# Gated attention and mixture of experts: projections without a set-up stage, a filled seam, and a last stage in 16 pieces

## The chip, the cores and the metric

One core of a Trainium2 chip runs the whole program in one launch. The metric is the device time of that launch in microseconds; the kernel before takes 1281.25 us (median of three runs, 1280.02 to 1283.17).

## The reference

Inputs are x (2 batches, 2048 tokens, 256 channels), the attention's weights and 32 routed plus 2 shared experts, all in f32. What is computed, shortened:

```python
x0 = layernorm(x)                                 # per token
xn = x0 / max(norm(x0) / 16, EPS) * g
uv = silu(xn @ uv_w.T)                            # 1152 columns: u 512, v 512, base 128
q, k = rope(base * gamma[0] + beta[0]), rope(base * gamma[1] + beta[1])
kernel = square(relu((q @ k.T + w_rel[j - i]) / sqrt(128)))    # 2048 x 2048 per batch
h = x0 * res_scale + (u * (kernel @ v)) @ o_w.T
x = x + layernorm(h)
xf = layernorm(x)                                 # 4096 tokens
scores = sigmoid(xf @ gate.T)                     # 32 experts in 8 groups: 4 groups, then 6 experts
y = sum of 6 weighted experts + shared experts    # expert: (silu(xf @ g.T) * (xf @ u.T)) @ d.T
return x + layernorm(y)
```

## The kernel before, in words

The 4096 tokens are eight blocks of 512 (TB = 4 tiles of 128), four blocks (NBB) a batch. Products in full precision are made of three matmuls over pairs of rounded values (`product`, lines 25 to 27: high by high, high by low, low by high); ScalarE makes the high part (a copy that rounds), VectorE the low part (a subtraction).

Stages, in order:

1. Set-up (lines 160 to 227), a block of its own with a barrier behind it: SP loads all weights and constants, ScalarE rounds uv_w, o_w and the gate, VectorE makes their low halves.
2. For each batch, projections of four blocks: `turn_block` transposes normalised x on TensorE (8 transposes into banks 6 and 7), `project_block` makes nine groups of six matmuls (four tiles of v, one of base, four of u) over six banks. ScalarE takes each with a silu. VectorE has the statistics (`block_stats`, L999), the normalising (L1009), the low halves (`split_x` L1021, `split_v` L1027, L1055, L1058) and the rotation of q (L1047 to L1051); GpSimd computes norm factors (L422 to L430) and rotates k (L439 to L443). Block n+1 is normalised while block n is projected.
3. For each batch, attention over 64 pairs (query block, key tile): `scores` (three matmuls, two pairs ahead), ScalarE with relu, square and copy (L816, L819, L822), VectorE with the low half (L1074), `accumulate_values` (twelve matmuls into banks 0 to 3). Between the tiles lie the finishing of the block before: `gate`, `split_gated`, `project_output`, `post_sum`, `post_norm`, and its routing, whose rows GpSimd scatters to DRAM (L475).
4. After batch 0's attention, its last block is finished alone: gate, split, output projection, sums and norms (`tail_sums`, `tail_norms`), and then batch 1 begins.
5. Shared experts and the last routing, the routed experts in units of 384 rows, and a last stage (from L1653): for each of the eight blocks SP loads six expert rows a token (3 MB, three buffers), TensorE sums four of them by a product with the identity (L1705), VectorE adds two and the shared result (L1739 to L1744) and takes statistics, GpSimd the factors, ScalarE normalises (L1715), VectorE adds the residual (L1756) and ScalarE stores the block (L1721).

The order of each engine's work is written out by hand; semaphores tie the engines, and every engine runs its list in order. SP's list is a list of DMA issues with waits in between, so a load behind a wait starts no earlier than that wait ends.

## Time and profile before

| what | value |
|---|---|
| median of three runs | 1281.25 us |
| the profiled execution's own time | 1280.64 us |
| its span | 1278.6 us |
| TensorE busy | 1110.8 us (87%) |
| VectorE busy | 766.4 us (60%) |
| ScalarE busy | 763.7 us (60%) |
| GpSimd busy | 597.6 us (47%) |
| mean granted clock | 0.953 |

A busy share is a mean over stages that have different limits, so the windows of the trace are read stage by stage. The granted clock is a share of 2.4 GHz: 0.5 is the lower level, 1.2 GHz, and 1.00 the full one. Idle time of an engine costs only where another waits for it at the end of the chain.

### The profile page before, as it was taken

How to read it: one execution, taken by the hardware profiler on the slowest of the kernel's cores; microseconds unless marked ns; L12 is line 12 of the kernel's file. 1: busy time of each engine (PE TensorE's matmuls, PEld its weight loads, DVE VectorE, ACT ScalarE, POOL GpSimd, SP SyncE). 2: the span in 40 equal slices, each digit the busy share in tenths (PEclk: the TensorE clock that was granted, in tenths of full speed). 3: DMA queues.
4: the chain of work that ended last, by engine and by line, in shares of the span. 5: the costliest groups of instructions: out<-in, count | busy, mean ns of one | idle time of the engine just before them, and what ended most of it. 6: DMA issues, size and time to landing. Idle time of an engine off the chain costs nothing. (4 is left out here: it accounts for less than half of the span.)

```text
span 1278.6 us, 21640 instructions
## 1 busy us (share of the span) xinstructions
PE 1110.8 (87%) x5802; PEld 926.0 (72%) x5802; DVE 766.4 (60%) x1982; ACT 763.7 (60%) x1502; POOL 597.6 (47%) x668
## 2 busy tenths in 40 slices
PE   0877999998976869999998998949999999998484
PEld 0656888886865647787877877739999999998231
DVE  2763144464647652455545575538888888887285
ACT  1645555655434645647554647529999999998022
POOL 1642001124335750535352457616777777777153
PEclk9978999999997989999999999969999999999698
DMA  4236311013123349223232254349999999996795
GB/s 130 83 129 223 109 34 33 34 35 125 42 70 95 111 173 313 99 75 111 80 110 80 80 193 141 109 140 321 315 317 326 320 319 321 327 323 218 311 417 204
DMA packets 79358, 223.56 MB, mean 175 GB/s; under 512 B 13474, under 2 KB 35362, under 8 KB 76706
## 3 DMA queue, kind: packets, MB, share of 16 engines
q1 hardware_dynamic: 53186, 147.29, 34.7%
q0 software_dynamic: 20736, 62.94, 12.9%
q10 hardware_dynamic: 5376, 12.58, 2.5%
q8 instruction: 31, 0.51, 0.2%
q14 instruction: 29, 0.24, 0.1%
HBM read 143.08 MB, written 96.89 MB: 188 GB/s over the span
## 5 line engine op out<-in xcount | busy, mean ns | idle before, releaser
L1479 POOL DMA_INDIRECT y_scratch<-y_out,y_index x240 | 236.7, 986 | 111.3 <-ACT y_out L1581 61.2
L1074 DVE TENSOR_TENSOR s_pairs<-s_f,s_pairs 128x512 fp32r<-128x512 f32 x128 | 88.5, 692 | 243.9 <-ACT s_pairs L822 243.7
L475 POOL DMA_INDIRECT rows_scratch<-token_rows,row_index x168 | 173.3, 1031 | 106.5 <-DVE row_index L1196 58.5
L25 PE MATMUL bank<-s_pairs,v_hi 128*128 128x512 f32 x512 | 208.3, 407 | 13.6 <-DVE s_pairs L1074 8.8
L27 PE MATMUL bank<-s_pairs,v_lo 128*128 128x512 f32 x512 | 203.9, 398 | 0.0
L26 PE MATMUL bank<-s_pairs,v_hi 128*128 128x512 f32 x512 | 203.6, 398 | 0.0
L816 ACT ACTIVATE s_f<-bank,last_bias 128x512 f32<-128x512 f32 x120 | 82.7, 689 | 194.9 <-PE bank L27 194.9
L25 PEld LDWEIGHTS bank<-s_pairs,v_hi 128*128 128x128 f32 x512 | 97.0, 189 | 40.4 <-issue 14.2
L25 PE MATMUL bank<-uT_hi,w_up_hi 128*128 128x384 f32 x320 | 116.2, 363 | 2.9 <-DVE w_up_lo L1621 2.1
L27 PEld LDWEIGHTS bank<-s_pairs,v_lo 128*128 128x128 f32 x512 | 97.6, 191 | 24.2
L26 PEld LDWEIGHTS bank<-s_pairs,v_hi 128*128 128x128 f32 x512 | 97.4, 190 | 21.6
L1581 ACT ACTIVATE y_out<-bank,y_weight 128x256 f32<-128x256 f32 x240 | 96.5, 473 | 21.0 <-PE bank L27 18.2
L27 PE MATMUL bank<-uT_hi,w_up_lo 128*128 128x384 f32 x320 | 108.4, 339 | 0.0
L26 PE MATMUL bank<-uT_lo,w_up_hi 128*128 128x384 f32 x320 | 108.2, 338 | 0.0
L1603 DVE TENSOR_TENSOR uT_lo<-bank,uT_hi 128x384 fp32r<-128x384 f32 x162 | 82.5, 550 | 15.3 <-ACT uT_hi L1556 15.2
L449 POOL TENSOR_SCALAR mv<-mv 128x2 f32<-128x2 f32 x16 | 3.8, 236 | 173.2 <-DVE mv L1093 172.8
L819 ACT ACTIVATE s_f<-s_f 128x512 f32<-128x512 f32 x128 | 80.9, 632 | 4.1
L822 ACT ACTIVATE s_pairs<-s_f 128x512 fp32r<-128x512 f32 x128 | 80.9, 632 | 4.1
L1705 PE MATMUL bank<-y_in,ident 128*128 128x512 f32 x128 | 58.4, 613 | 27.3 <-DMA y_in<-y_scratch 27.3
L1508 PE MATMUL bank<-ident,x_rows 128*128 128x128 f32 x486 | 67.6, 276 | 15.4 <-DMA x_rows<-rows_scratch 15.4
L1556 ACT ACTIVATE uT_hi<-bank 128x384 fp32r<-128x384 f32 x162 | 71.2, 499 | 9.7 <-PE bank L1508 9.6
L25 PE MATMUL bank<-w_down_hi,unit_pair_hi 128*128 128x256 f32 x240 | 67.6, 282 | 2.4 <-DVE unit_pair_lo L1636 2.4
(269 smaller groups left out, 2768.4 us busy)
## 6 DMA issues: line engine op xcount, KB each, us to landing
x_rows<-rows_scratch SPq DMA_DIRECT2D x81, 480.0 KB
w_raw<-in_expert_w SPq DMA_DIRECT2D x81, 384.0 KB
y_in<-y_scratch SPq DMA_DIRECT2D x8, 3072.0 KB, 17.6
rows_scratch<-in_fill_rows SPq DMA_DIRECT2D x32, 480.0 KB, 14.6
u_scratch<-u_blk ACTq DMA_DIRECT2D x8, 1024.0 KB, 3.9
u_blk<-u_scratch SPq DMA_DIRECT2D x8, 1024.0 KB, 4.9
x_res<-in_x SPq DMA_DIRECT2D x8, 512.0 KB, 3.9
x_scratch<-x_res SPq DMA_DIRECT2D x8, 512.0 KB, 2.9
```

The source lines that it names most:

```text
L25: pe.matmul(out, w[0], x[0], start=first, stop=False)
L26: pe.matmul(out, w[0], x[1], start=False, stop=False)
L27: return pe.matmul(out, w[1], x[0], start=False, stop=last)
L475: pool.indirect_dma_start(rows_dram, bass.IndirectOffsetOnAxis(ap=row_index[slot(B)][:, t, c:c + 1], axis=0), token_rows[slot(B)][:, t, :] ...
L816: act.activation(s, bank[4 + j % 2][:], ACT.Relu, bias=last_bias[:], scale=SCORE_SCALE).then_inc(Z["scores_taken"], 1)
L819: act.activation(s, s, ACT.Square).then_inc(Z["squared"], 1)
L822: act.activation(s_hi[j % 2], s, ACT.Copy).then_inc(Z["s_hi_ready"], 1)
L1074: dve.tensor_tensor(s_lo[j % 2], s_f32[:, j % 2, :], s_hi[j % 2].bitcast(F32), ALU.subtract).then_inc(Z["s_lo_ready"], 1)
L1479: pool.indirect_dma_start(y_dram, bass.IndirectOffsetOnAxis(ap=y_index[k][:, t:t + 1], axis=0), y_out[k][:, t, :], None).then_inc(M[scatte ...
L1556: act.activation(uT[k % 2][0][:, c, :], bank[4 + c][:, 0:N_UNIT], ACT.Copy).then_inc(M["x_hi"], 1)
L1581: act.activation(y_out[k][:, t, :], bank[6 + t // 2][:, t % 2 * D:(t % 2 + 1) * D], ACT.Copy, scale=y_weight[k][:, t:t + 1]).then_inc(M["y ...
L1603: dve.tensor_tensor(uT[k % 2][1][:, c, :], bank[4 + c][:, 0:N_UNIT], uT[k % 2][0][:, c, :].bitcast(F32), ALU.subtract).then_inc(M["x_lo"], 1)
```

## The change

- The set-up block and its barrier go. Its loads are issued in the main block: x's block 0 first, then eight small constants, block 1, the rope tables, blocks 2 and 3, o_w, twelve more small ones; ScalarE issues the load of uv_w. uv_w is rounded and split ahead of the first projection; o_w and the gate within the first attention (key tiles 4 and 5 of block 0).
- x is normalised two blocks ahead. Four homes for x (`x_home`: x_in, x_alt, x_res or x_in again, and the memory of s_f32) and two for its transpose (`xT_home`: s_pairs and the first half of each pair) make room for it. Mean and rstd are kept in arrays over all tiles, without the two copies.
- Transposes go to banks 4 and 5 and come after the third group; the projections run over four banks (0 to 3).
- GpSimd no longer rotates k. `rotate` on VectorE does q and k in ten instructions. Rounding and splitting q and k of block n comes within block n+1, for the last block within attention (key tile 2).
- Attention waits tile by tile for the keys and values that it uses, not for all projections of the batch.
- Between the batches TensorE transposes the first block of batch 1 at once, does three groups, then the output projection of batch 0's last block, and goes on; VectorE gates and splits beside it, takes the sums (`post_sum`) within the next three blocks of projections and the norms (`post_norm`) in attention at key tiles 1 and 3. x1 of that block is stored then.
- The last stage works on 16 half blocks (HT = 2 tiles), with six buffers of 1.5 MB, three `total` buffers, one bank a piece, and the residual of piece m-2 added after the sum of piece m.

The core of the diff:

```diff
+
+            by_row = s_f32[:].rearrange("p a (t d) -> p (a t) d", d=D)
+            x_home = lambda n: (x_in[:], x_alt[:], x_res[:] if n < NBB else x_in[:], by_row)[n % NBB]
+
+            xT_home = lambda a: ([s_pairs[:, h * DC:(h + 1) * DC, :] for h in range(2)] if a % 2 == 0 else
+                                 [h[:, 0:DC, :] for h in pair])
...
             x1_loaded = [sem(attn, f"x1_loaded{n}") for n in range(NBLK)]
             N_GROUPS = 2 * EC + 1
-            TURN_AFTER = 6
+            TURN_AFTER = 2
+            GROUP_BANKS = 4
             block = attn.enter_context(nc.Block())
 
...
             def _(sp):
+                sp.dma_start(x_home(0), blocks(x)[0]).then_inc(x_loaded[0], 16)
+                for dst, src in small_a:
+                    sp.dma_start(dst, src).then_inc(Z["small_a"], 16)
+                sp.dma_start(x_home(1), blocks(x)[1]).then_inc(x_loaded[1], 16)
                 for name in ahead:
...
                 def load_x(n):
-                    sp.wait_ge(Z["x_turned"], DC * (n - 1) + AHEAD)
-                    sp.dma_start(x_bufs[n % 2][:], blocks(x)[n]).then_inc(x_loaded[n % 2], 16)
-
-                def load_rope(n, a):
-                    sp.wait_ge(Z["qk_lo_ready"], 2 * n + AHEAD)
+                    if n in (NBB, NBB + 1):
+                        sp.wait_ge(Z["x_turned"], DC * (n - NBB + 1) + AHEAD)
+                    if n == NBB + 2:
+                        sp.wait_ge(Z["x_turned"], DC * (n - 1) + AHEAD)
+                    if n == NBB + 3:
+                        sp.wait_ge(Z["s_lo_ready"], NJ * NBB + AHEAD)
+                    sp.dma_start(x_home(n), blocks(x)[n]).then_inc(x_loaded[n], 16)
+
+                def load_rope(n):
+                    a = n % NBB
+                    sp.wait_ge(Z["q_ready"], n + AHEAD)
+                    sp.wait_ge(Z["k_ready"], n + AHEAD)
...
-                            load_x(first + a + 2)
+                    if bt > 0:
+                        load_x(first + 3)
+                        load_x(first + 2)
+                    load_rope(first + 1)
+                    if bt == 0:
+                        load_x(NBB)
+                    load_rope(first + 2)
+                    if bt == 0:
+                        load_x(NBB + 1)
+                    load_rope(first + 3)
+                    if bt == 0:
+                        load_rope(NBB)
                     sp.wait_ge(Z["u_stored"], 16 * (first + NBB) + 16)
                     load_u(first)
                     if bt == BATCH - 1:
...
+                        B = first - 1
+                        scatter(B - 2, 9, 13)
+                        norm_factors(first + 2)
+                        scatter(B - 2, 13, 18)
+                        norm_factors(first + 3)
+                        scatter(B - 2, 18, 22)
+                        post_rstd(B, 0)
+                        scatter(B - 2, 22, ALL)
+                        post_rstd(B, 1)
+                        rows_rstd(B, 0)
+                        rows_rstd(B, 1)
+                        scatter(B - 1, 0, 9)
                     for ib in range(1, NBB):
...
             def _(pe):
                 def turn_block(n, a):
                     pe.wait_ge(Z["xn_ready"], n + 1)
-                    pe.wait_ge(Z["xT_hi_ready"], DC * n + AHEAD)
-                    pe.wait_ge(Z["xT_lo_ready"], DC * n + AHEAD)
+                    if n == 0:
+                        pe.wait_ge(Z["small_a"], SMALL_A)
+                    elif a == 0:
+                        pe.wait_ge(Z["scores_taken"], NJ * n + AHEAD)
+                    else:
+                        pe.wait_ge(Z["xT_hi_ready"], DC * n + AHEAD)
+                        pe.wait_ge(Z["xT_lo_ready"], DC * n + AHEAD)
                     for c in range(DC):
                         for t in range(TB):
-                            last = pe.transpose(bank[6 + c][:, t * P:(t + 1) * P],
-                                                x_bufs[a % 2][:, t, c * P:(c + 1) * P], ident[:])
+                            last = pe.transpose(bank[4 + c][:, t * P:(t + 1) * P],
+                                                x_home(n)[:, t, c * P:(c + 1) * P], ident[:])
                         last.then_inc(Z["x_turned"], 1)
...
+                    if n == 0:
+                        pe.wait_ge(Z["uv_lo"], DC)
                     for grp in range(N_GROUPS):
-
-                        back = (3, 9, 6)[grp // 3]
-                        pe.wait_ge(Z["proj_taken"], N_GROUPS * n + grp - back + 1 + AHEAD)
+                        at = a * N_GROUPS + grp
+                        if at >= GROUP_BANKS:
+                            pe.wait_ge(Z["proj_taken"], N_GROUPS * n + grp - GROUP_BANKS + 1 + AHEAD)
...
                                 f = 2 * E if grp == TB else (grp - TB - 1) * P
                                 w = [h[:, c, f:f + P] for h in uv_w]
                                 r = [h[:, c, :] for h in x_]
-                            last = product(pe, bank[grp % 6][:], w, r, c == 0, c == DC - 1)
+                            last = product(pe, bank[at % GROUP_BANKS][:], w, r, c == 0, c == DC - 1)
                         last.then_inc(Z["proj_done"], 1)
-                        if grp == TURN_AFTER and a + 1 < NBB:
-                            turn_block(n + 1, a + 1)
+                        if grp == TURN_AFTER:
+                            if a == 0 and n > 0:
+                                project_output(n - 1, 0, True)
+                                project_output(n - 1, 1, True)
+                            if a + 1 < NBB:
+                                turn_block(n + 1, a + 1)
 
...
+                    elif j == 0:
+                        pe.wait_ge(Z["qk_lo_ready"], 2 * (I + 1) + AHEAD)
                     pe.wait_ge(Z["scores_taken"], I * NJ + j - 1 + AHEAD)
                     k = [h[:, j * P:(j + 1) * P] for h in kT]
                     q = [h[:, i0:i0 + BLK] for h in qT]
...
@@ -720,24 +730,11 @@
                     last.then_inc(Z["units_turned"], 1)
 
                 for bt in range(BATCH):
...
+                            round_qk(n - 1)
                         if grp == TURN_AFTER and a + 1 < NBB:
                             take_x(n + 1, a + 1)
                     act.wait_ge(Z["proj_taken"], N_GROUPS * (n + 1) + AHEAD)
                     act.dma_start(u_dram[n], u_blk[:]).then_inc(Z["u_stored"], 16)
-                    cols = slice(a * BLK, (a + 1) * BLK)
-                    act.wait_ge(Z["q_ready"], n + 1 + AHEAD)
-                    act.activation(qT[0][:, cols], q_parts[0][:, cols], ACT.Copy).then_inc(Z["q_hi_ready"], 1)
-                    act.wait_ge(Z["k_ready"], n + 1 + AHEAD)
-                    act.activation(kT[0][:, cols], k_parts[0][:, cols], ACT.Copy).then_inc(Z["k_hi_ready"], 1)
 
                 def take_scores(bt, tile):
                     ib, j = tile
...
-                    step.then(dve.tensor_tensor(q1, q1, sin_blk, ALU.mult))
+                    dve.tensor_tensor(q1, q1, sin_blk, ALU.mult)
+                    dve.tensor_tensor(k0, k0, cos_blk, ALU.mult)
+                    step.then(dve.tensor_tensor(k1, k1, sin_blk, ALU.mult))
                     dve.tensor_tensor(q0, q0, q1, ALU.add).then_inc(Z["q_ready"], 1)
-                    if ahead_:
-                        split_x(n + 1, a + 1)
+                    dve.tensor_tensor(k0, k0, k1, ALU.add).then_inc(Z["k_ready"], 1)
+
+                def split_qk(n):
+                    cols = slice(n % NBB * BLK, (n % NBB + 1) * BLK)
                     dve.wait_ge(Z["q_hi_ready"], n + 1)
-                    dve.tensor_tensor(qT[1][:, cols], q0, qT[0][:, cols].bitcast(F32),
+                    dve.tensor_tensor(qT[1][:, cols], q_parts[0][:, cols], qT[0][:, cols].bitcast(F32),
                                       ALU.subtract).then_inc(Z["qk_lo_ready"], 1)
                     dve.wait_ge(Z["k_hi_ready"], n + 1)
                     dve.tensor_tensor(kT[1][:, cols], k_parts[0][:, cols], kT[0][:, cols].bitcast(F32),
                                       ALU.subtract).then_inc(Z["qk_lo_ready"], 1)
+
+                def split_block(bt, a):
+                    n = bt * NBB + a
+                    split_v(n, a, 0)
+                    split_v(n, a, 1)
+                    if a > 0:
+                        split_qk(n - 1)
+                    split_v(n, a, 2)
+                    if a + 1 < NBB:
+                        split_x(n + 1, a + 1)
+                    split_v(n, a, 3)
+                    if a < 2:
+                        block_stats(n + 2)
+                    if bt > 0 and a > 0:
+                        for t in ((0,), (1, 2), (3,))[a - 1]:
+                            post_sum(bt * NBB - 1, t, True)
+                    if bt == 0 and a == 2:
+                        prepare_small()
+                    rotate(n, a)
+                    if a < 2:
+                        normalise_block(n + 2)
+
+                def prepare_small():
+                    dve.wait_ge(Z["small_b"], SMALL_B)
+                    dve.tensor_scalar(last_bias[:], last_bias[:], SCORE_SCALE, None, ALU.mult)
+                    dve.memset(ones[:], 1.0)
+                    dve.memset(count[:], 0.0)
+                    dve.memset(unit_pair[:], 0.0)
+                    dve.tensor_copy(before[:], before_f32)
+
+                    for t in range(1, TB):
+                        last = dve.tensor_scalar(first_place[:, t:NT:TB], first_place[:, t:NT:TB],
+                                                 -float(CHOICES * t), None, ALU.add)
+                    last.then_inc(Z["consts_ready"], 1)
+                    dve.wait_ge(Z["consts_ready"], 2)
+
+                def split_uv(c):
+                    dve.wait_ge(Z["uv_hi"], c + 1)
+                    dve.tensor_tensor(uv_w[1][:, c, :], uv_raw[:, c, :], uv_w[0][:, c, :].bitcast(F32),
+                                      ALU.subtract).then_inc(Z["uv_lo"], 1)
+
+                def split_o():
+                    dve.wait_ge(Z["w_hi"], 1)
+                    for c in range(EC):
+                        dve.tensor_tensor(o_w[1][:, c, :], o_raw[:, c, :], o_w[0][:, c, :].bitcast(F32), ALU.subtract)
+                    dve.tensor_tensor(gate_w[1][:], gate_raw[:], gate_w[0][:].bitcast(F32),
...
+                            post_norm(I - 1, j, True)
+
+                dve.memset(half[:], 0.5)
+                dve.memset(minus_half[:], -0.5)
+                dve.memset(minus_one[:], -1.0).then_inc(Z["consts_ready"], 1)
                 block_stats(0)
+                block_stats(1)
+                split_uv(0)
                 normalise_block(0)
+                split_uv(1)
+                split_x(0, 0)
+                normalise_block(1)
                 for bt in range(BATCH):
                     first = bt * NBB
-                    split_x(first, 0)
+                    if bt > 0:
+                        gate(first - 1, range(0, 2))
+                        split_x(first, 0)
+                        gate(first - 1, range(2, EC))
+                        split_gated(first - 1)
                     for a in range(NBB):
                         split_block(bt, a)
                     attend(bt)
-                    gate(first + NBB - 1)
-                    split_gated(first + NBB - 1)
-                    if bt < BATCH - 1:
-                        tail_sums(first + NBB - 1)
-                        tail_norms(first + NBB - 1)
+                gate(NBLK - 1)
+                split_gated(NBLK - 1)
...
-            RING = 3
-            y_in = [sb(f"y_in{k}", [P, TB, CHOICES, D]) for k in range(RING)]
-            total = [sb(f"total{k}", [P, TB, D]) for k in range(2)]
-            stats4 = [sb(f"stats4_{k}", [P, TB, 6]) for k in range(2)]
+
+            RING, HT = 6, TB // 2
...
-                        sp.wait_ge(S4["pe_summed"], n - RING + 1)
-                    sp.dma_start(y_in[n % RING][:], y_rows(n)).then_inc(y_loaded[n], 16)
+                for m in range(NH):
+                    if m >= RING:
```

## Rows read from the trace of the kernel before

**Rows 1.** windows: us, length, busy us of five engines, clock, DMA share, GB/s.

```profile
33.60:104.80 71.20, 59.42 (x240) 46.91 (x240) 50.04 (x89) 42.79 (x73) 39.63 (x43) 0.90 0.27 96
118.90:369.90 251.00, 245.65 (x1159) 198.31 (x1157) 114.25 (x300) 138.68 (x221) 54.24 (x77) 1.00 0.21 71
1190.00:1258.50 68.50, 51.26 (x112) 21.62 (x112) 42.40 (x82) 12.44 (x24) 22.33 (x24) 0.90 1.00 405
```

**Rows 2.** timeline of the start: start us, us, engine, line, operation, out<-in, shapes.

```profile
3.10 1.10 SPq L192 DMA_DIRECT2D ident<-in_identity  x1
7.61 1.24 SPq L192 DMA_DIRECT2D bet<-in_beta  x2
17.39 2.62 DVE L223 TENSOR_TENSOR uv_w_lo<-uv_raw,uv_w_hi 128x1152 fp32r<-128x1152 f32 x2
22.02 1.41 DVE L999 BATCH_NORM_STATS2 stats<-x_in 128x6 f32<-128x256 f32 x4 [0.53 <-PEq L168]
23.93 0.23 POOL L422 TENSOR_SCALAR norm_tmp<-mv 128x4 f32<-128x4 f32 x1 [23.51 <-DVE mv L1002]
28.71 1.38 DVE L1009 TENSOR_SCALAR x_in<-x_in,mv,norm_scale 128x256 f32<-128x256 f32 x4 [4.87 <-POOL norm_scale L430]
33.59 0.77 PE L25 MATMUL bank<-uv_w_hi,pair 128*128 128x512 f32 x1 [1.46 <-ACT pair L774]
```

**Rows 3.** the timeline of TensorE in two projections.

```profile
44.79 1.04 PE L530 MATMUL bank<-ident,x_alt 128*128 128x128 f32 x8
101.94 0.39 PE L27 MATMUL bank<-pair,uv_w_lo 128*128 128x512 f32 x1
103.33 0.39 PE L27 MATMUL bank<-pair,uv_w_lo 128*128 128x512 f32 x1
```

**Rows 4.** groups by line, 30 to 121 us: count, busy us, mean ns, idle before.

```profile
L1027 DVE TENSOR_TENSOR v_lo<-v_full,v_hi 128x512 fp32r<-128x512 f32 x16 | 11.2, 717 | 13.1 <-ACT v_hi L785 13.0
L1050 DVE TENSOR_TENSOR q_part<-q_part,rope 128x512 f32<-128x512 f32 x4 | 6.0, 1511 | 0.0
L785 ACT ACTIVATE v_hi<-v_full 128x512 fp32r<-128x512 f32 x16 | 10.1, 632 | 0.5
L783 ACT ACTIVATE v_full<-bank 128x512 f32<-128x512 f32 x16 | 9.6, 599 | 12.4 <-PE bank L27 11.5
```

**Rows 5.** the timeline of VectorE rotating in the second batch.

```profile
430.86 0.69 DVE L1049 TENSOR_TENSOR q_part<-q_part,rope 128x512 f32<-128x512 f32 x1
432.19 0.69 DVE L1051 TENSOR_TENSOR q_part<-q_part,q_part 128x512 f32<-128x512 f32 x1
449.14 1.63 DVE L1049 TENSOR_TENSOR q_part<-q_part,rope 128x512 f32<-128x512 f32 x1
```

**Rows 6.** the timeline of TensorE at the hand-over to attention.

```profile
109.36 0.77 PE L25 MATMUL bank<-qT_hi,kT_hi 128*128 128x512 f32 x1 [4.93 <-DVE kT_lo L1058]
113.85 0.77 PE L25 MATMUL bank<-s_pairs,v_hi 128*128 128x512 f32 x1 [1.59 <-ACT s_pairs L822]
118.86 0.39 PE L25 MATMUL bank<-qT_hi,kT_hi 128*128 128x512 f32 x1
```

**Rows 7.** the timeline of TensorE in the seam between the batches.

```profile
374.91 0.55 PE L25 MATMUL bank<-o_w_hi,pair 128*128 128x256 f32 x1 [5.03 <-issue]
378.12 0.28 PE L25 MATMUL bank<-o_w_hi,pair 128*128 128x256 f32 x1
379.18 0.28 PE L25 MATMUL bank<-o_w_hi,pair 128*128 128x256 f32 x1
476.99 0.77 PE L25 MATMUL bank<-s_pairs,v_hi 128*128 128x512 f32 x1 [1.59 <-ACT s_pairs L822]
```

**Rows 8.** end of the chain of waits: start us, us, what.

```profile
1258.55 7.15 PE bank L1705 x16
1269.01 1.12 POOL mv L1686
1274.00 1.23 DVE x L1756
```

468 lines of the change are left out of this document (221 added, 247 removed).

## The prediction

> **What bounds the kernel now.** I read the page first: the slices of busy time show TensorE near nine tenths except at the first four slices, the twelfth to fifteenth, one near 835 us (from routing to the experts, which the change leaves alone) and the last four. Then the windows, cut at those places [rows 1]: TensorE's busy time is the first one behind the length; in attention it is 245.65 of 251.00 us at granted clock 1.00, the full 2.4 GHz, so what is late there on other engines costs nothing until it stops TensorE. In the first projections it is busy 59.42 of 71.20 at clock 0.90. In the last stage the DMA share is 1.00 for 68.5 us. Then the timeline around each hole: the start [rows 2], a projection [rows 3 to 5], the hand-over to attention [rows 6], the seam between the batches [rows 7], and last the chain of waits, which explains only the final stage [rows 8]. So the time to win is TensorE's waiting outside attention and whatever follows the last load.
>
> **Start.** Before, the first projection matmul starts at 33.59 [rows 2]. The barrier goes and block 0 of x is loaded first. The path is then: the first x at about 0.7; eight small loads, whose issue before took 5.1 us (3.10 to 8.85 less about 0.65 for res_scale) and so ends near 6.3; their landing, for which no row stands alone, taken at 2.2 us, between 0 and the 3.35 us of a 512 KB store at the end of the kernel [rows 8]: 8.5. GpSimd's factors run from 23.93 to 28.71, 4.8 us [rows 2], and now wait for these loads: 13.4 with a gap. VectorE meanwhile does the statistics of two blocks (1.8 us each with the 0.38 of the aggregates) and half of the split of uv_w (2.62 for two, so 1.3) and is free near 12.6, so GpSimd ends last. From normalising to the first matmul it stays 4.9 us (28.71 to 33.59); the second half of the split, 1.3 us, fits while TensorE turns. Start 18.3, between 16 and 21.5; gain 15.3.
>
> **Projections, batch one.** A block needs 54 matmuls. Six take 1.39 us (101.94 to 103.33), so 54 take 12.6; the eight transposes 1.04 [rows 3]; a block is 13.65, the last 12.6. Four are 53.5, and the first seven run at the low clock, some 0.42 instead of 0.23 us apart (twelve in 5.01 us, 113.85 to 118.86 [rows 6]), 1.4 us more: 54.9. Now the others in such a block. ScalarE: four tiles of v (0.60 and 0.63 each), three operations for base, four for u, two for x, two for q and k, together 11.6 us [rows 4]. Against 13.65 the four banks (six before) suffice: the bank that the fifth group wants was emptied three groups earlier. VectorE: splits of v 2.8, of x 1.4, of q and k 1.4, statistics 1.8, normalising 1.4, and the rotations. These are ten instructions instead of five. Their mean was 1511 ns in one form [rows 4], but where GpSimd did no rotation of its own beside them two took 1.33 us together (430.86 to 432.19), and beside GpSimd one took 1.63 [rows 5]. GpSimd no longer rotates, so I take 0.63: 6.3 us. The bounds are 5.5 and 15.1. Sum 15.1 us in the two blocks that prepare another, 11.9 in the two that don't. So VectorE is 1.5 us slower than TensorE per block just where it normalises two blocks ahead, and the turning of blocks 2 and 3 waits a little: 2 us in all, between 0 and 6. What gives way is the wait at each block's start, which stood in that window as 11.8 us idle. Phase 56.9 instead of 71.2; gain 14.3. The bank moves, the dropped copies of mean and rstd (0.3 us a block) and the hoisted rope loads have the same answer: beside TensorE's matmuls, nothing, and without that cover some 0.3 us a block.
>
> **Hand-over.** Before, the last projection ends at 104.8, scores wait 4.93 us for the split keys, the values 1.59 more, and TensorE runs its first twelve value matmuls at the low clock: 113.85 to 118.86 for what takes 2.8 at 0.2335 each. So steady attention began in effect at 116.06, 11.3 after the end [rows 6]. After, scores need only the key tiles they use and start at once. The last rotation ends some 2.7 us after the last matmul, the split scores follow it, values start at +3.5, and an idle stretch of about 2 us may or may not bring the low clock (2.2 us). I take 5, between 3.5 and 9; gain 6.3.
>
> **Seam.** Before, from the last value matmul at 369.9 [rows 1, 7]: gating and splitting 5.0 us, output projection, sums, transposes, then four blocks and the same hand-over; with values at 476.99, 363.1 us after those of batch one, steady attention in effect at 479.2: 109.3 us. After: transposes of the next block at once, its split and the gating beside, first projection at about 2.8; four blocks 50.4, three turns 3.1, output projection 48 matmuls of which nine take 1.06 at full clock (378.12 to 379.18), 5.7, laid between two groups. It needs the gated halves: two gates, two splits of x, two gates, four splits on VectorE end near 6.5, three groups near 6.9, so no stall. VectorE's blocks carry four post sums more (1.6 us each). Block 1 has 16.7 against 13.65, so turning block 3 is late: 4 us for all, between 1 and 12. Hand-over 5.5. Sum 2.8 + 50.4 + 3.1 + 5.7 + 4 + 5.5 = 71.5; gain 37.8. GpSimd has there 24 row scatters of about 1.3 us, two factors of 4.8 and the post factors, some 45 us in 66: hidden, and before, it did the rotations of k too. SP is moved as well: it now waits for the last sums in attention before it issues batch two's fill loads and the stores of x1, some 15 us later; the next residual is wanted a whole query block (about 56 us) on.
>
> **In attention** four post norms (6.8 us), the late split of block 3, the weights' rounding and split (1.6 and 1.65 us) and one more block's statistics come on top. TensorE's tile lasts 3.5 us and two are in flight; VectorE was busy 114 of 251 [rows 1]. Cost 1.5, from 0 to 6.
>
> **Last stage.** DMA share 1.00 until 1258.5, so pieces don't move the last landing but by 1 us, as more of the output is stored before it. Behind it: TensorE 7.15 to 1265.70, VectorE to 1269.01, GpSimd and ScalarE to 1274.00 (five us), the residual 1.23, the store 3.35 [rows 8]: 20.1. With half a block: 3.6 + 1.7 + (2.5 + 1.1) + 0.7 + 2.7, with gaps 12.5. The store's 2.7 is chosen between 1.7 (half) and 3.35 (no less). Gain 7, between 5 and 9.
> The Trainium skill (DMA: Bandwidth & Descriptors, Anatomy of one DMA) gives a transfer a fixed part of about 2.0 us plus bytes by rate. By that the half store would be 2.0 + 0.6, an estimate of 2.6, and the sum would move by 0.1.
>
> **Sum**, against the profiled execution (1280.6 us, 2.0 around its span of 1278.6; the median is 1281.3): 15.3 + 14.3 + 6.3 + 37.8 - 1.5 + 7 = 79.2, so 1201.4; I say 1202.
>
> **Rivals.**
> (a) VectorE's order is late throughout: each wait between its dependent instructions counts, blocks last 2 us longer than summed. Then the eight blocks cost some 16 us more: 1218. For: its 15.1 and 16.7 are above TensorE's 13.65. Against: two blocks of each batch have slack.
> (b) The rotations stay slow, now against GpSimd's scatters: ten at 1.6 us, 16 instead of 6.3, on the path in the second batch: four blocks by 9.7, 1240. Against: the 430.86 rows stand amid scatters and are fast.
> The Trainium skill (SBUF — State Buffer, Who interferes with whom) says that a VectorE instruction with two SBUF inputs contends with a GpSimd one that reads SBUF; were a scatter such a reader, this rival would hold.
> (c) The seam isn't filled: some wait on a shared buffer puts the output projection or x of block 2 behind the old order, and half of the seam's gain stays away; with the start as computed, 1202 + 19 to 38: 1235.
> (d) Slower: four banks put TensorE and ScalarE in lockstep. Each of 72 groups would show its wait; from 79.2/72 = 1.1 us a group on all is lost, at 1.25 (a whole silu and copy) the time is 1291. Against: ScalarE's 11.6 in 13.65.
> (e) Better: VectorE never stops TensorE, clocks hold at both hand-overs: 1191.
>
> **Numbers.** Forecast 0.60 (own range 1193 to 1213), (a) 0.20, (b) 0.05, (c) 0.08, (d) 0.02, (e) 0.05. The range 1191 to 1230 holds the forecast, (e) and (a) and leaves out half of the rest. 0.3% (4 us) is what a measurement tells from no change; only (d) is slower: faster 0.97, same 0.01, slower 0.02.
>
> **What would show it.** First projection matmul near 18; four blocks of projections in 55 to 59 us with TensorE over 90% busy; values again at near 80; the seam near 72; rotations at 0.6 to 0.7 us; GpSimd with no operations of 512 columns; last landing to end near 12.5. Wrong: transposes waiting for a normalised block for over 3 us, TensorE waiting for ScalarE at each group, or attention under 97% busy.

## The result and the profile after

The changed kernel takes 1193.63 us (median of four runs, 1193.37 to 1196.85) against 1281.26 for the kernel before; the ratio is 0.9321, with an interval from 0.9306 to 0.9335. The forecast was 1202 with a range of 1191 to 1230: the direction and the range held, the time came out 8 us lower. The profiled execution took 1193.37 us, 1.9 around its span of 1191.5, which was 1278.6 before, so 87.1 us of span have to be found. One execution of a later run (1590.68 us, at a granted clock of 0.652) was in a slower state and is left out; all other times here are of fast executions.

First the page of the changed kernel: TensorE's busy time, and the 40 slices for TensorE, VectorE and TensorE's granted clock.

```profile
PE 1091.7 (92%) x5802; PEld 917.9 (77%) x5802; DVE 764.0 (64%) x2030; ACT 760.8 (64%) x1502; POOL 552.4 (46%) x660
...
PE   3999999998999999999999889589999999998586
...
DVE  4962354655569743646455756268888888887397
...
PEclk9999999999999999999999999789999999999699
```

Only the first slice, the routing near two thirds of the span, and the last stage are left with holes. The seam, four slices before, cannot be found in TensorE's row any more; it shows as a 9 and a 7 of VectorE in the thirteenth and fourteenth.

The windows of the changed kernel, cut at the same events as [rows 1] (window in us, its length, busy us of TensorE, weight loads, VectorE, ScalarE and GpSimd, granted clock, DMA share, GB/s), are: first projections, attention of batch one, seam, last stage up to its last landing, and what follows it.

```profile
20.55:77.10 56.55, 55.71 (x240) 44.91 (x241) 45.62 (x100) 41.26 (x72) 11.96 (x19) 1.00 0.35 111
77.10:333.25 256.15, 248.30 (x1178) 202.56 (x1176) 123.80 (x324) 145.31 (x235) 61.57 (x88) 0.99 0.26 92
333.25:397.00 63.75, 60.03 (x298) 49.58 (x297) 54.95 (x114) 45.46 (x78) 29.13 (x32) 1.00 0.33 119
...
1109.10:1179.10 70.00, 57.16 (x120) 23.09 (x120) 51.53 (x113) 14.70 (x28) 30.74 (x56) 0.91 1.00 404
1179.10:1191.50 12.40, 3.70 (x8) 1.44 (x8) 6.72 (x16) 2.76 (x6) 4.21 (x8) 0.80 0.27 90
```

The first line answers to 71.20 us with 59.42 busy at clock 0.90: TensorE is now busy 55.71 of 56.55 at 1.00. It lost waiting, and the time that it spent at the lower of its two levels. GpSimd's 39.63 us in that window are 11.96, as it rotates nothing; VectorE's 50.04 are 45.62, although it took over k's rotation. The fourth line has the DMA share at 1.00 as before.

Where the 87.1 us of span come from, measured between the same events of both traces ("in effect" is the start of steady attention, counted as in the prediction):

| Part | before | after | gain | forecast |
|---|---|---|---|---|
| start to first projection matmul | 33.6 | 20.55 | 13.0 | 15.3 |
| projections of batch one | 71.2 | 56.6 | 14.6 | 14.3 |
| hand-over, in effect | 11.3 | 5.5 | 5.8 | 6.3 |
| attention of batch one | 253.8 | 250.6 | 3.2 | -1.5 with the next but one |
| seam, in effect | 109.3 | 69.5 | 39.8 | 37.8 |
| attention of batch two up to the last stage | 711.0 | 706.4 | 4.5 | (above) |
| last stage | 88.4 | 82.3 | 6.1 | 7 |

One row is counted by an assumption of the prediction's: that steady attention of batch two began in the kernel before at 479.2 us. Its trace has the first twelve value matmuls of that batch from 476.99 to 481.40, so it began at 478.6, and 0.6 us of the seam's 39.8 belong to the row below it.

The rows behind it. TensorE's timeline in the changed kernel (start us, us, engine, line, operation, what, count, idle before and its releaser): the start of the projections, three turns of batch one, the hand-over; then the seam.

```profile
20.55 0.77 PE L25 MATMUL bank<-uv_w_hi,s_pairs 128*128 128x512 f32 x1 [1.46 <-ACT s_pairs L775]
...
27.35 1.03 PE L517 MATMUL bank<-ident,x_alt 128*128 128x128 f32 x8
...
41.18 1.09 PE L517 MATMUL bank<-ident,x_res 128*128 128x128 f32 x8 [0.37 <-DVE x_res L1036]
...
55.32 1.09 PE L517 MATMUL bank<-ident,s_f 128*128 128x128 f32 x8 [0.47 <-DVE s_f L1036]
...
77.14 0.40 PE L25 MATMUL bank<-qT_hi,kT_hi 128*128 128x512 f32 x1
...
81.25 0.77 PE L25 MATMUL bank<-s_pairs,v_hi 128*128 128x512 f32 x1 [2.56 <-ACT s_pairs L832]
...
85.42 0.39 PE L25 MATMUL bank<-qT_hi,kT_hi 128*128 128x512 f32 x1
...
333.25 1.04 PE L517 MATMUL bank<-ident,x_in 128*128 128x128 f32 x8
...
336.03 0.47 PE L25 MATMUL bank<-uv_w_hi,s_pairs 128*128 128x512 f32 x1 [1.75 <-DVE s_pairs L1044]
...
340.31 0.28 PE L25 MATMUL bank<-o_w_hi,pair 128*128 128x256 f32 x1
...
359.82 1.09 PE L517 MATMUL bank<-ident,x_in 128*128 128x128 f32 x8 [0.30 <-DVE x_in L1036]
...
375.17 1.09 PE L517 MATMUL bank<-ident,s_f 128*128 128x128 f32 x8 [1.67 <-DVE s_f L1036]
...
401.09 0.47 PE L25 MATMUL bank<-s_pairs,v_hi 128*128 128x512 f32 x1 [2.54 <-ACT s_pairs L832]
```

A row without brackets had no idle time before it. So block 1 is turned without any wait, blocks 2 and 3 wait 0.37 and 0.47 us, and in the seam the transposes of the new batch follow the last value matmul at once. The output projection starts at 340.31 with no bracket: its gated operands were there. The scores follow the last projection at once (77.14, against a wait of 4.93 in [rows 6]), but the values wait 2.56 us, and in this execution their first matmuls then run at the low clock: 81.25 to 85.42 is 4.17 us for what takes 2.8. At the second hand-over the wait is 2.54 and the twelve take 4.41.

VectorE's timeline in the last rotation of batch one of the changed kernel, same columns:

```profile
74.06 0.55 DVE L1062 TENSOR_SCALAR q_part<-base,gam,bet 128x512 f32<-128x512 f32 x1 [1.14 <-ACT base L802]
...
76.01 0.69 DVE L1066 TENSOR_TENSOR q_part<-q_part,rope 128x512 f32<-128x512 f32 x1
...
79.15 0.69 DVE L1071 TENSOR_TENSOR k_part<-k_part,k_part 128x512 f32<-128x512 f32 x1
```

Ten instructions from 74.06 to 79.84 are 5.8 us; [rows 4] had 1.51 us for one of them, [rows 5] 0.69.

And the end of the changed kernel's chain of waits (start us, us, what), which answers to [rows 8]:

```profile
1179.18 3.71 PE bank L1780 x8
...
1184.82 0.58 POOL mv L1768
...
1185.48 1.02 POOL rstd L1769
...
1188.24 0.69 DVE x L1830
```

TensorE's 7.15 us behind the last landing are 3.71, VectorE's last addition is 0.69 instead of 1.23, but GpSimd's pow, over two columns where it had four, is 1.02 instead of 1.05. That is no fixed price: the same instruction over two columns takes 0.71 to 0.73 us nearly everywhere in attention (lines 427 and 435) and 1.13 to 1.20 in the earlier pieces of this stage. Why it differs is open. From the last landing to the end it is 12.4 us, 20.1 before.

### The profile page after: what moved, and what is told of

Read it like the earlier page. It is cut to its first block and busy times, and to the rows that moved or that the text cites. A ratio compares the mean times of both kernels' runs of the same rounds, so it can differ in the third digit from the quotient of the medians.

```text
span 1191.5 us, 21741 instructions
## 1 busy us (share of the span) xinstructions
PE 1091.7 (92%) x5802; PEld 917.9 (77%) x5802; DVE 764.0 (64%) x2030; ACT 760.8 (64%) x1502; POOL 552.4 (46%) x660
## 5 line engine op out<-in xcount | busy, mean ns | idle before, releaser
L25 PE MATMUL bank<-s_pairs,v_hi 128*128 128x512 f32 x512 | 206.3, 403 | 15.5 <-DVE s_pairs L1143 8.8
L26 PE MATMUL bank<-s_pairs,v_hi 128*128 128x512 f32 x512 | 201.3, 393 | 0.0
L25 PEld LDWEIGHTS bank<-s_pairs,v_hi 128*128 128x128 f32 x512 | 97.0, 190 | 41.5 <-issue 15.3
L1780 PE MATMUL bank<-y_in,ident 128*128 128x512 f32 x128 | 60.9, 627 | 22.1 <-DMA y_in<-y_scratch 22.1
```

The lines of the kernel that those rows point to most:

```text
L25: pe.matmul(out, w[0], x[0], start=first, stop=False)
L26: pe.matmul(out, w[0], x[1], start=False, stop=False)
L1780: last = pe.matmul(pe_sum(m), ident[:], y_in[m % RING][:, :, c, :], start=c == 0, stop=c == PE_ROWS - 1)
```

## The experiments

The changed kernel was also measured again with nothing changed, beside three of the others (the same place in the kernel before, eight pieces, seam not filled), and gave the reference for all.

> The changed kernel once more, unchanged, beside the others of this call. If the cadence of the value matmuls belongs to the place of s_pairs (195616), plain tiles last 3.455 us again and the time is 1193.6; if it was chance of one execution or chip, tiles lie between 3.46 and 3.51 and the time at 1194 to 1200.

It took 1193.50 us (1191.86 to 1194.88; ratio 0.9317, 0.9302 to 0.9333). "Against the changed kernel" below means 1193.5. Its profiled execution took 1191.86 us, and TensorE's timeline at its first hand-over differs from the one above:

```profile
81.01 0.47 PE L25 MATMUL bank<-s_pairs,v_hi 128*128 128x512 f32 x1 [2.57 <-ACT s_pairs L832]
...
83.85 0.39 PE L25 MATMUL bank<-qT_hi,kT_hi 128*128 128x512 f32 x1
```

The wait is the same, 2.57 us, but the twelve value matmuls take 2.84 us, at the full clock, and 2.83 at the second hand-over. So a wait of this length may or may not bring the low clock. Of the 18 hand-overs with a wait of 2.54 to 2.58 us in the nine traces that have one (this one, the changed kernel's and seven below), seven show matmuls at the low clock and eleven none. Two executions of one kernel can differ by 1.3 to 3 us through this alone.

### Why attention got faster instead of slower

Nothing in the change touches the value matmuls (`accumulate_values`), yet they came at a closer distance. TensorE's timeline in the middle of batch one's attention, kernel before: the first of twelve value matmuls, and the score matmul behind the last.

```profile
202.76 0.39 PE L25 MATMUL bank<-s_pairs,v_hi 128*128 128x512 f32 x1
...
205.57 0.40 PE L25 MATMUL bank<-qT_hi,kT_hi 128*128 128x512 f32 x1
```

The same of the changed kernel:

```profile
204.98 0.40 PE L25 MATMUL bank<-s_pairs,v_hi 128*128 128x512 f32 x1
...
207.74 0.39 PE L25 MATMUL bank<-qT_hi,kT_hi 128*128 128x512 f32 x1
```

The twelve value matmuls take 2.81 us before (202.76 to 205.57) and 2.76 after, both at the full clock, and a whole tile 3.51 and 3.46. Averaged over some 35 undisturbed tiles of batch one it is 0.2341 and 0.2302 us a matmul. Over 128 tiles a difference of 0.052 us a tile is 6.6 us. The change moved buffers in SBUF, because mean, rstd and the norm factors are now kept for all tiles, 160 bytes more; the moving operand of these matmuls is s_pairs, which began at byte 195456 of each partition before and begins at 195616 after. The first guess was the remainder of that address by 64 (0 before, 32 after), and it was tested from both sides by pads in front of s_pairs.

```diff
             s_f32 = sb("s_f32", [P, 2, BLK])
+            pad_a = sb("pad_a", [P, 8])
             s_pairs = sb("s_pairs", [P, 4, BLK], F32R)
+            pad_b = sb("pad_b", [P, 8])
```

In the changed kernel:

> The changed kernel, with s_pairs alone moved by 32 bytes (a pad of 32 bytes a partition before it, another behind it). In the trace of before a plain attention tile (15 matmuls) lasts 3.51 us, in the trace of after 3.455, and 128 of them make 6.8 us that my sum didn't hold. s_pairs began at byte 195456 of its partition before (a multiple of 64) and begins at 195616 after (32 past one). Theory A (the address): the twelve value matmuls that read s_pairs stream slower from the multiple of 64. Then this kernel has tiles of 3.51 us and a time of 1193.6 + 6.8 = 1200.4. Rival B (something else of the change, as less traffic of VectorE and GpSimd or the steadier clock): tiles stay at 3.455 and the time at 1193.6.

It took 1197.56 us (1195.72 to 1198.11; ratio 0.9343, 0.9326 to 0.9359), tile 3.487, 0.2328 us a matmul. In the kernel before:

> The kernel before, with s_pairs alone moved by 32 bytes in the same way, from 195456 to 195488. Theory A: plain tiles go from 3.51 to 3.455 us, time 1281.3 - 6.8 = 1274.5 (ratio 0.9947). Rival B: unchanged, 1281.3.

It took 1279.86 (ratio 0.9988, 0.9974 to 1.0002), tile 3.493, 0.2334. The same 32 bytes put ahead of all weights instead (one pad before uv_w), so that every attention buffer behind it moves:

> The changed kernel with everything from uv_w on moved by 32 bytes: uv_w, qT, kT, pair and s_pairs then begin at multiples of 64, xT 32 past one. It shows whether the residue decides for every operand. Theory A in its strong form (a moving operand at a multiple of 64 is slower): values slow (3.51 a tile), u groups of the projections slow (0.2335 instead of 0.2290 us a matmul), scores no faster: about 1201. If stationary and moving operand count by their distance rather than by residue, values keep 3.455 where all move together except v (v stays): then only the spacing tells. Rival B: nothing moves, 1193.6.

This took 1196.42 (ratio 0.9335, 0.9315 to 0.9355), tile 3.494, 0.2334. So moving the buffer in the changed kernel costs 3 to 4 us by the medians (3.3 and 2.3 by the ratios, whose intervals overlap with the changed kernel's), and most of the closer distance is gone. The answer lies between the two theories, 1200.4 and 1193.6. A place with remainder 32 also did not give the kernel before the fast distance: the guess about 64 fell. Then the kernel before got a pad of 160 bytes ahead of base, which gives s_pairs exactly the changed kernel's address, 195616:

```diff
             norm_tmp = sb("norm_tmp", [P, 2, TB])
+            pad_a = sb("pad_a", [P, 40])
             base = sb("base", [P, 2, BLK])
```

> The kernel before with a pad of 160 bytes ahead of base, so that base, s_f32, s_pairs, x_res and the rest stand at exactly the addresses of the changed kernel. The residue of 64 has fallen (moved to 32 past one, before's tiles went from 3.51 to 3.49 only; moved to a multiple, after's went from 3.455 to 3.487). Theory A' (the place as such, by a finer rule): value matmuls at 0.230 us instead of 0.234, tiles 3.455, 128 x 0.052 = 6.6 us less: 1274.8. Rival B: as before, 1281.4.

It took 1276.58 us (1274.03 to 1279.30; ratio 0.9965, 0.9952 to 0.9979). TensorE's timeline of this kernel, same stretch:

```profile
207.59 0.40 PE L25 MATMUL bank<-s_pairs,v_hi 128*128 128x512 f32 x1
...
210.35 0.39 PE L25 MATMUL bank<-qT_hi,kT_hi 128*128 128x512 f32 x1
```

2.76 us for the twelve, in the kernel before: the place alone does it, and is worth 3.8 us by the medians, 5.2 by the profiled spans (1278.6 and 1273.4). Steady attention, from its start in effect to the last value matmul and added over both batches, shows it most clearly: 512.9 us in the kernel before, 507.0 with the pad, 506.8 in the changed kernel. One more place, 64 bytes behind the changed kernel's (195680, a pad of 16 columns):

> The changed kernel with s_pairs and all behind it moved by 64 bytes (195680), for the cadence of the value matmuls alone: 195616 gave 0.230 us, 195648 0.233, 195488 0.233, 195456 0.234. If a residue of 64 or 32 counted with the others, it would be 0.230 again; if only the one place is good, 0.233.

0.2332 us a matmul and a tile of 3.49; the single time was 1193.24. Steady attention took 511.2 us in both batches, 4.2 more than in the repeated changed kernel (507.0). The single time hides that: this execution kept the full clock at both hand-overs, and from the last value matmul to the first load of the last stage it took 449.1 us, the shortest of all fourteen traces (449.1 to 452.8). Of six layouts tried (s_pairs at 195456, 195488, 195616, twice at 195648, 195680) only 195616 gives 0.230. That the distance depends on where the buffers lie is shown; by what rule is open, and so is whether the address of s_pairs alone counts or its position to other buffers, since each pad moved those behind it too (in the first two runs the second pad moves them by 64 bytes). In steady attention the two groups do not touch: 506.8 to 507.5 us in the nine traces with s_pairs at 195616, 511.2 to 512.9 in the other five. A single time settles nothing here at 4 us, but this stretch does.

### The parts of the change, undone one at a time

**k rotated by GpSimd again**, in its place among GpSimd's factors, VectorE rotating q only.

```diff
+                def rotate_k(n, a):
...
+                    pool.tensor_tensor(k0, k0, cos_blk, ALU.mult)
+                    step.then(pool.tensor_tensor(k1, k1, sin_blk, ALU.mult))
+                    pool.tensor_tensor(k0, k0, k1, ALU.add).then_inc(Z["k_ready"], 1)
...
-                    dve.tensor_tensor(k0, k0, cos_blk, ALU.mult)
-                    step.then(dve.tensor_tensor(k1, k1, sin_blk, ALU.mult))
-                    dve.tensor_tensor(k0, k0, k1, ALU.add).then_inc(Z["k_ready"], 1)
```

> One part of the change undone: GpSimd rotates k again (between its norm factors), VectorE q alone, five instructions. My prediction took 6.3 us for ten on VectorE alone. Main theory (the two engines hold each other up): VectorE's five last 6 to 7 us as before (operations of 1.1 to 1.8 us), so VectorE wins nothing, GpSimd needs 7.5 us for k, the norm factors behind it come later, and the last k of a batch ends some 2 us later: 1193.6 + 2 to 8, about 1199. Rival (VectorE was the bound of the projections, so relieving it of five instructions helps): faster by 2 to 5 us, 1190.

It took 1215.16 us (1214.18 to 1216.72; ratio 0.9486, 0.9467 to 0.9505): 21.6 more than the changed kernel. Both theories were far off. Groups by line of this experiment, 20 to 80 us (line, engine, operation, shapes, count, busy us, mean ns, idle before and its releaser):

```profile
L1071 DVE TENSOR_TENSOR v_lo<-v_full,v_hi 128x512 fp32r<-128x512 f32 x14 | 12.6, 920 | 5.8 <-ACT v_hi L814 5.8
...
L431 POOL TENSOR_TENSOR k_part<-k_part,rope 128x512 f32<-128x512 f32 x3 | 5.2, 1743 | 0.0
...
L1086 DVE TENSOR_TENSOR q_part<-q_part,rope 128x512 f32<-128x512 f32 x3 | 3.2, 1053 | 0.0
...
L804 ACT ACTIVATE kT_hi<-k_part 128x512 fp32r<-128x512 f32 x3 | 1.9, 631 | 12.9 <-POOL k_part L432 12.9
```

and its TensorE timeline:

```profile
47.16 0.50 PE L25 MATMUL bank<-pair,uv_w_hi 128*128 128x512 f32 x1 [1.01 <-ACT v_full L812]
...
60.12 1.09 PE L538 MATMUL bank<-ident,s_f 128*128 128x128 f32 x8 [2.48 <-DVE s_f L1057]
...
90.64 0.76 PE L25 MATMUL bank<-s_pairs,v_hi 128*128 128x512 f32 x1 [4.09 <-ACT s_pairs L853]
```

GpSimd needs 7.1 us for one block's k (38.88 to 45.96: 1.02, 0.79, 1.80, 1.74, 1.62 and gaps), and ScalarE, which takes its work strictly in order, stands 12.9 us in three waits for it. While it stands, the four banks fill and TensorE waits for v_full (1.01 us in the row) and, at 51.78, for base (0.83); that is the lockstep which the forecast's rival (d) had put on all groups, here brought about by a late k. On top, both engines slow each other: VectorE's split of v takes 920 ns in the mean (687 in the changed kernel), the rotation of q 1053 (684). Values start at 90.64 instead of 81.25, and those of the second batch at 420.65 instead of 401.09. So with the rest of the change in place, leaving k on GpSimd costs 21.6 us, where the prediction priced the move only as a cost on VectorE. Two things besides GpSimd's speed are in that number. Here k stands behind the norm factors of a later block, which run from 33.21 to 38.60 and wait for that block's statistics; the kernel before had k first (44.10 to 51.11) and the factors behind it (from 54.32). And there it worked over six banks. Neither k ahead of the factors nor six banks was tried.

The Trainium skill (SBUF — State Buffer, Who interferes with whom) says that a VectorE instruction with both inputs in SBUF contends with a GpSimd instruction that reads SBUF. These rows agree with it: 920 against 687 ns on one side, and GpSimd's rope product at 1743 ns on the other.

**One block ahead instead of two.**

```diff
+                    if a in (1, 2):
+                        block_stats(n + 1)
                     split_v(n, a, 0)
                     split_v(n, a, 1)
+                    if a in (1, 2):
+                        normalise_block(n + 1)
...
-                    if a < 2:
-                        block_stats(n + 2)
...
-                    if a < 2:
-                        normalise_block(n + 2)
```

> The changed kernel with x normalised one block ahead where the change made it two: statistics and normalising of blocks 2, 3, 6 and 7 stand again at the head of the block before, all else as changed. Main theory (what paid in the projections is that the chain statistics, GpSimd's factors, normalising no longer stands before a turn): the chain needs 1.8 + 4.8 + 1.4 us and begins when VectorE is through with the last rotation, some 3 us into the block, while TensorE wants to turn 4.2 us in: about 7 us waiting at each of four turns, less what VectorE has caught up: 1193.5 + 20 to 28, about 1217. Rival (VectorE's total of work is the bound, so the order matters little): under 8 us, 1201.

It took 1226.25 us (1224.34 to 1227.44; ratio 0.9565, 0.9550 to 0.9579), 32.7 more: the main theory, 9 us short in size. TensorE's timeline of this kernel at the first of the two late turns of batch one:

```profile
46.61 1.97 PE L517 MATMUL bank<-ident,x_res 128*128 128x128 f32 x8 [6.78 <-DVE x_res L1036]
...
48.23 0.78 PE L25 MATMUL bank<-uv_w_hi,pair 128*128 128x512 f32 x1
```

The four turns concerned wait 6.78, 6.58, 6.70 and 6.84 us, 26.9 together, where the changed kernel waits 0.37, 0.47, 0.30 and 1.67: 24.1 more. Behind each wait the transposes take 1.97 instead of 1.09 and a projection matmul 0.78 instead of 0.48, because the clock has fallen in the wait. So 24.1 of the 32.7 us are waits; the other 8.6 are some 2 a turn, and that is what the slow stretch costs: from the turn to the seventh matmul behind it are 4.32 us (46.61 to 50.93) where the changed kernel takes 2.32 (41.18 to 43.50).

This is not the order of the kernel before. It keeps the turn behind the third group, and the kernel before turned behind the seventh, where in batch one the normalised block was always there (the turns at 44.79, 61.06 and 82.04 have no idle time before them). So 32.7 us is what one block ahead costs together with the early turn, and no share of the 87. One block ahead with the late turn was not tried.

**Seam not filled**: gating and both halves of the splits first, then the output projection, then the transposes.

```diff
-                            if a == 0 and n > 0:
-                                project_output(n - 1, 0, True)
-                                project_output(n - 1, 1, True)
...
+                    if bt > 0:
+                        project_output(first - 1, 0, True)
+                        project_output(first - 1, 1, True)
                     turn_block(first, 0)
```

> The changed kernel with the seam's filling undone and nothing else: gates and splits of batch 0's last block come first on VectorE and ScalarE, then TensorE's output projection, then the transposes and splits of batch 1's first block; sums and norms stay where the change put them. Main: TensorE idles 5 us for the gates and about 2 at the transposes, against 1.75 now, and works at the low clock for a stretch: 1193.6 + 5 to 8 = 1200. Rival (the filling is the bulk of the seam's gain of 39.8 us): 15 us or more, 1209 and up.

It took 1200.58 us (1199.77 to 1201.66; ratio 0.9370, 0.9353 to 0.9387), 7.1 more. TensorE's timeline in its seam:

```profile
336.76 0.55 PE L25 MATMUL bank<-o_w_hi,pair 128*128 128x256 f32 x1 [5.03 <-issue]
...
347.97 0.47 PE L25 MATMUL bank<-uv_w_hi,s_pairs 128*128 128x512 f32 x1 [1.68 <-ACT s_pairs L775]
```

The wait of 5.03 us is the one of [rows 7], and the output projection starts at the low clock behind it. The second batch's first scores start at 403.18 instead of 397.00. So of the 39.8 us that the seam gained, some 7 come from filling it. The rest is read from the traces: from the last value matmul of one batch to the first of the next, TensorE's waits add up to 34.3 us in the kernel before and 6.3 in the changed one. Of the 34.3, 9.3 (2.56 and 6.69) stand before the first block of the new batch, where VectorE and then ScalarE were still held by the sums and norms of the old one (`tail_norms`). This run leaves these where the change put them, so what their move is worth was not tried.

**The last stage in eight pieces**, as before.

```diff
-            RING, HT = 6, TB // 2
...
-            y_in = [sb(f"y_in{k}", [P, HT, CHOICES, D]) for k in range(RING)]
+            y_in = [sb(f"y_in{k}", [P, TB, CHOICES, D]) for k in range(RING)]
```

> The changed kernel with the last stage of before (eight blocks of 3 MB). Main: the stage went from 88.4 to 82.3 us, all of it behind the last landing, so this costs 6.1: 1199.7, and from the last landing to the end it is 20 us again instead of 12.3. Rival (the loads themselves flow better in small pieces, or the gain comes from the earlier first landing): the last landing after the stage's start moves too, by more than 2 us.

It took 1198.53 us (median of three executions; ratio 0.9357, 0.9337 to 0.9378), 5.0 more. Its stage begins at 1106.44 and the last load lands at 1174.84, 68.4 us later; with 16 pieces it was 69.9 (1109.19 to 1179.13), so the finer pieces cost 1.5 before the landing and give back 7.7 behind it.

### The start, and a version that beats both

In the changed kernel's start, x block 0 landed only at 7.79 us, beside the 1.15 MB of uv_w which ScalarE issues at the same time. So ScalarE's load was held back.

```diff
+                act.wait_ge(x_loaded[0], 16)
                 act.dma_start(uv_raw[:], uv_wT.rearrange("(c p) n -> p c n", p=P)).then_inc(Z["uv_loaded"], 16)
```

> The changed kernel with the load of uv_w issued only when block 0 of x has landed. In the trace of after, x and uv_w are issued together at 0.72 us and x is read at 7.79, where my path had the eight small loads as the last thing, at 8.5; statistics end at 9.6 and the factors begin at 9.81. Main: x alone lands near 4.5, statistics end near 6.4, the small loads near 8.2 end last: factors begin 1.5 us sooner, first projection near 19: 1192.0. Rival (uv_w, then landing 3 us later, ends last through its rounding and splitting): no gain or 1 us loss, 1193.5 to 1194.5.

It took 1193.38 us (1188.92 to 1195.58; ratio 0.9301, 0.9282 to 0.9320): nothing gained that can be told. In this kernel's timeline of the start, uv_w is issued at 4.28, when x is there, 3.5 us sooner, but:

```profile
4.41 1.24 SPq L311 DMA_DIRECT2D bet<-in_beta  x2
...
10.38 0.23 POOL L412 TENSOR_SCALAR norm_tmp<-mv 128x4 f32<-128x4 f32 x1 [9.96 <-DMA bet<-in_beta]
```

GpSimd's factors wait for the small constants, whose issue ends at 5.65 and which land at 10.38, 4.7 us later. They and not x ended the wait. The first six of them landed 2.1 to 3.1 us after the start of their issue, the last two 5.2 and 5.3, beside uv_w and block 1. In the changed kernel the last of them was there at about 9.6, just as the statistics ended (9.62). So GpSimd begins 0.57 us later than in the changed kernel (9.81) and needs 0.55 less (10.38 to 15.63), as VectorE's split of uv_w now falls partly beside a product that takes 0.69 instead of 0.20 us, and the pow before it keeps its 1.04; the first transposes start at 17.15, where they started at 17.13. No gain is what the rival expected, but not for its reason, a late uv_w.

Then, on top of it, the scores of the first tile of each batch were laid behind the seventh group of the last block, with ScalarE taking the first of them and VectorE splitting it inside the last rotation, so that the values need not wait at the hand-over.

```diff
+                        if grp == 6 and a == NBB - 1:
+                            for j in range(2):
+                                scores(n - a, 0, j)
...
-                    for ib, j in KEY_TILES[:2]:
-                        scores(first, ib * BLK, j)
```

> e8 and, besides, the scores of the first two key tiles laid between the seventh and eighth group of the last block of each batch's projections; ScalarE takes the first of them there, and VectorE splits it within the last rotation. In the trace of after TensorE idles 2.54 to 2.56 us before the first value matmul, in batch one at the low clock afterwards (twelve matmuls in 4.2 instead of 2.8 us). Main (the idle time is only the round trip of the first scores): it nearly goes, 3.5 us in batch one, 2.5 in batch two: e8 less 6, 1186. Rival (VectorE, busy with the last rotation, ends last, so that the split is only moved): less than 2 us.

It took 1188.28 us (1185.08 to 1189.31; ratio 0.9265, 0.9252 to 0.9278), 5.1 less than the run before it on the same chip, and less than both kernels. TensorE's timeline of this kernel:

```profile
75.04 0.40 PE L25 MATMUL bank<-qT_hi,kT_hi 128*128 128x512 f32 x1
...
80.27 0.47 PE L25 MATMUL bank<-s_pairs,v_hi 128*128 128x512 f32 x1 [0.89 <-ACT u_blk L809]
...
83.11 0.39 PE L25 MATMUL bank<-qT_hi,kT_hi 128*128 128x512 f32 x1
```

The wait of 2.56 us is 0.89, at both hand-overs, and the twelve value matmuls take 2.84 us. Against the run before it the waits give 3.3 us. The clock gives 1.5 more, all at the second hand-over (4.35 us for the twelve there): at the first that run had kept the full clock by itself. Together these 4.8 are most of the 5.4 us between the two profiled spans (1192.2 and 1186.8). That the shorter wait always keeps the clock is not shown by two hand-overs.

## Why the prediction was right, and where it was not

**The mechanism held**, though one link of it was not tried. TensorE's waiting outside attention was the time to win. The 11.8 us of idle in batch one's window were nearly all waits of 2.66, 5.52 and 3.23 us at the heads of three blocks. TensorE and VectorE at the second of them, kernel before:

```profile
70.47 0.77 PE L25 MATMUL bank<-uv_w_hi,pair 128*128 128x512 f32 x1 [5.52 <-issue]
...
63.25 1.52 DVE L1047 TENSOR_SCALAR q_part<-base,gam,bet 128x512 f32<-128x512 f32 x1
...
69.09 1.28 DVE L1021 TENSOR_TENSOR pair<-bank,pair 128x512 fp32r<-128x512 f32 x2
```

TensorE starts 0.1 us after VectorE's low half of x (`split_x`, 69.09 to 70.37) is done, and that stood behind q's rotation (63.25 to 69.17), slow beside GpSimd's k. So these waits were not for a normalised block. The change puts `split_x` ahead of the rotation, turns earlier and takes k off GpSimd; the first two were never undone by themselves, and the run with one block ahead brings a different wait. The four blocks took 56.6 us (56.9 summed), the last stage's tail 12.4 (12.5), the hand-over gave 5.8 (6.3).

**The step that was mis-sized is "in attention"**, the largest miss. The sum had a cost of 1.5 us, from 0 to 6, and the two stretches gave 7.7 instead: 9.2 us off, more than the whole distance between 1202 and 1193.6. VectorE's extra work there cost nothing: TensorE is idle 5.29 us in the 251 us from 82.00 to 333.00, and was idle 5.35 in the 251 of [rows 1]. But the price of a value matmul was left as it was (0.2335 in the prediction), and it fell to 0.230 with the place of s_pairs. Steady attention fell by 6.1 us (512.9 to 506.8), and the place alone, in the kernel before, brings 5.9 of them; 0.052 us a tile gives 6.6. The rest of the 7.7 lies behind attention, in stages that the change leaves alone, from the last value matmul to the last stage's first load: 452.1 and 450.0 us in the two traces, where all traces lie between 449.1 and 452.8, so this part is no more than one execution differs from another. The bounds were of cost only: no gain was left open there, although the change moves buffers. The other terms nearly cancel: seam +2.0, projections +0.3, start -2.3, hand-over -0.5, last stage -0.9; with the 9.2 that is 7.8 of the 8.0 us between the sum, 1201.4, and the profiled 1193.4. That they cancel is luck.

**The start** gave 13.0 instead of 15.3. Two terms. The small constants were taken to land 2.2 us behind the end of their issue, and x not to matter. The last of them landed 3.7 us behind it in the changed kernel and 4.7 where x was out of the way, and x landed at 7.79, so that its statistics ended only at 9.62. The two together let the factors begin at 9.81 instead of 8.5. And the factors took 5.8 us instead of 4.8 (9.81 to 15.6). The timeline of the start of the changed kernel shows why:

```profile
12.69 1.32 DVE L1119 TENSOR_TENSOR uv_w_lo<-uv_raw,uv_w_hi 128x1152 fp32r<-128x1152 f32 x1
12.84 2.07 POOL L417 TENSOR_TENSOR norm_tmp<-norm_tmp,minus_one 128x4 f32<-128x4 f32 x1
```

A pow over four columns takes 2.07 us while VectorE's split of uv_w runs, a subtraction of two SBUF operands, and 1.04 before it (10.13) and in the kernel before. The prediction put the split there, beside the factors, at nothing.

**VectorE's order.** The turns of blocks 2 and 3 waited 0.84 us in batch one (2 forecast) and 1.97 in batch two (4 forecast for all). The rotations measured 5.8 us against 6.3. Here the unknown was bounded from 5.5 to 15.1 and the choice near the lower end was right.

**The seam** gave 39.8 instead of 37.8, by those shorter waits. The output projection caused none.

**The hand-over**: the low clock came after 2.56 us of idle in this execution, one of the two branches that the prediction left open in its 5 us. In the repeated one it did not come, and values were in effect steady 4.2 us after the last projection instead of 5.5. The 5 lies between the two.

**The last stage** gave 6.1 instead of 7: 7.7 us behind the last landing (7.6 summed), less 1.5 before it instead of 1; the sum had been rounded up from 6.6. The last store took 2.6 us (1188.93 to 1191.54) where the prediction chose 2.7, with 2.6 as its estimate from the page. That page fits its figure to transfers that GpSimd issues, and ScalarE issues this one.

**The rivals.** (a) VectorE late throughout and (c) seam not filled fall by the turns and by 340.31 without a wait. (b) falls too: the products and sums of the second batch's rotations have means of 683 to 693 ns. Twelve of the 24 ran beside GpSimd's norm factors, but only one beside a row scatter (384.94, 0.69 us). In the kernel before five more ran beside scatters alone, three of them from 430.86 on, at 0.68 to 0.69. (d), lockstep over four banks, is not seen in the changed kernel, but the run with k on GpSimd shows it as soon as ScalarE is held up. (e), 1191, rests on no turn that waits and a clock that holds at both hand-overs. The turns do wait. The clock fell at both hand-overs in the first profiled execution and held at both in the repeated one, 1191.86 us. So half of (e) comes true in some executions.

**What the parts are worth**, each undone alone in the changed kernel: two blocks ahead 32.7, k off GpSimd 21.6, the filled seam 7.1, the pieces 5.0; and the place of s_pairs 3.8 to 5.9. These are no shares of the 87 us, though with the 13.0 of the start they come near it. The first two act on the same blocks, and neither brings back the order of the kernel before. Not tried by themselves are `split_x` ahead of the rotation, the early turn, the four banks, the sums and norms of the last block moved out of the seam, and attention that waits tile by tile.

## What to carry to other kernels

Where TensorE waits at the seams of a pipeline, look at what the waiting block needs of the slow engines, and at what stands ahead of that in their lists; prepare it earlier, here a whole block. The waits of 6.6 to 6.8 us here were each followed by a stretch at the low clock, those of 2.5 us in some executions only, so removing a wait can give more than its length. An in-order engine between two others (here ScalarE) turns one late operand into a stop for all the work behind it; price an operation that is moved off a slow engine by who waited for it, not only by what it costs where it goes. And after any change that adds, drops or resizes a buffer, read the matmuls' distance again before giving a few us to the change itself. A stretch that is nearly all matmuls settles such a difference where whole times do not.
